# Level 1's convolution over the text: from diagonal matmuls and shifted multiply-adds to one Toeplitz matmul per channel

### Which function is being tuned?

```python
c_t = attn_mean @ V ; c_t = c_t * text_mask          # top-32 attention, mean over 4 heads
x = layernorm(x_text, g_norm_in, b_norm_in)
scale_in, shift_in = split(c_t @ W_film_in + b_film_in)
x = x * (1 + mod_gate * scale_in) + mod_gate * shift_in          # input film
y = s4d(x)      # per channel d: y[n] = sum_{m<=n} K[d, n-m] x[m] + x[n] * D_skip[d], 64 tokens
scale_out, shift_out = split(c_t @ W_film_out + b_film_out)
y = y * (1 + mod_gate * scale_out) + mod_gate * shift_out        # output film
xt = x_text + y                                                  # then layernorm, FFN, layernorm
```

### Which lines change?

The convolution becomes, for each channel d, one product with a 64 x 64 Toeplitz matrix T_d[m, n] = K[d, n-m], in token layout: tokens m of a sequence on the partitions as the contraction. The upper and the lower 64 partitions hold the two sequences of a tile, so each channel has two matmuls, each of 64 x 64 weights and 16 moving columns (the 16 tiles), on the upper left and the lower right quarter of the array.

More of the change, by code:

```diff
@@ L1095, with stage_l1_attention @@
 TAKEN = -3e38
-def stage_l1_attention(core, film_ctxT, modT):
+def stage_l1_attention(core, film_ctxT, mod, film, toeplitz, lags):
     nc = core.nc
@@ L1200, in body @@
                         weigh(t - 1)
+                    if t == 0:
+                        pe.wait_ge(toeplitz.lags_ready, 1)
+                        film.spread_on_tensor(pe, p_film)
+                    if has(t, -2):
+                        film.on_tensor(pe, p_film, t - 2)
+                pe.transpose(p_film[:, 1, 0:D], core.padded_kernel[:], core.ident[:]).then_inc(toeplitz.turned, 1)
                 keys_input(0)
@@ L1271, in normed @@
                 def normed(t):
[L1272 to L1275, removed]
+                    act.activation(xn[:], core.x[:, t, :], ACT.Identity, bias=minus[:, t:t + 1], scale=core.rstd[:, t:t + 1])\
+                        .then_inc(xn_ready, 1)
+                    act.activation(mod[:, t, :], core.x[:, t, :], ACT.Identity, bias=minus2[:, t:t + 1], scale=rstd2[:, t:t + 1])\
+                        .then_inc(film.normed_twice, 1)
                 def keys_input(t):
@@ L1385, in _ @@
             def _(pe):
[L1386 to L1412, removed]
-                    for i in range(TC):
[L1414 to L1419, removed]
+                def film_out(c):
+                    if c >= 2:
+                        pe.wait_ge(out_ready, 2 * (c - 1))
+                    for i in range(TC):
+                        t = c * TC + i
+                        last = pe.matmul(p_film[:, c % 2, i, :], film.film_ctxT[:, t * P:(t + 1) * P],
+                                         film.weights_out[:].rearrange("p n d -> p (n d)"), start=True, stop=True)
+                    last.then_inc(film_done, 1)
@@ L1421, in _ @@
+                for b in range(NC):
+                    convolved(b)
+                    if b < 2:
+                        film_out(b + 2)
             @block.scalar
             def _(act):
[L1423 to L1435, removed]
+                act.wait_ge(minus_ready, 1)
+                for t in range(NT):
+                    last = act.activation(z[:, t, :], core.x[:, t, :], ACT.Identity, bias=minus[:, t:t + 1], scale=core.rstd[:, t:t + 1])
+                    if t % TC == TC - 1:
+                        last.then_inc(z_ready, 1)
@@ L1493, in stage_l1_ffn @@
+                dve.wait_ge(stored, NC)
+                for t in range(NT):
+                    last = dve.bn_stats(stats[:, t, :], text.data[:, t, :])
+                last.then_inc(stats_ready, 1)
+                dve.wait_ge(stats_ready, 1)
+                for t in range(NT):
+                    last = dve.bn_aggr(text.mv[:, t, :], stats[:, t, :])
+                last.then_inc(stats_ready, 1)
+                dve.wait_ge(stats_ready, 2)
 def stage_l1_ffn(core, text, moe):
```

222 lines of the change are left out of this document (133 added, 89 removed).

### What did one profiled run look like?

How to read it: one execution, slowest core, us unless ns; L and a number is a source line. 1 busy time by engine, 2 the same in 40 slices (tenths; PEclk the granted TensorE clock), 3 DMA queues, 4 the chain that set the end, 5 groups by cost and what they waited for, 6 DMA issues and landing times. The chain is left out here.

```text
span 1217.1 us, 20836 instructions
## 1 busy us (share of the span) xinstructions
PE 802.9 (66%) x7404; PEld 586.4 (48%) x7404; DVE 819.1 (67%) x2428; ACT 408.8 (34%) x752; POOL 384.7 (32%) x483
## 2 busy tenths in 40 slices
PE   4884687477776964915759926644979999932232
PEld 2563343255553863604448923513567787730121
DVE  4997476688885995565458855666535565558985
ACT  4885531323222102303222214231544444422220
POOL 2444898123234022031724420001002221213553
PEclk9998798555557966955579975775979999985555
DMA  8300000000000004000154420000000000000000
GB/s 315 137 2 2 1 0 1 1 1 1 1 1 0 1 1 75 12 0 33 50 158 154 162 93 1 1 1 0 1 1 3 2 2 3 2 1 1 9 9 18
DMA packets 23014, 38.22 MB, mean 31 GB/s; under 512 B 2514, under 2 KB 13235, under 8 KB 22308
## 3 DMA queue, kind: packets, MB, share of 16 engines
q1 hardware_dynamic: 20644, 32.24, 8.3%
q0 software_dynamic: 2272, 4.69, 1.2%
HBM read 18.37 MB, written 8.33 MB: 22 GB/s over the span
## 5 line engine op out<-in xcount | busy, mean ns | idle before, releaser
L360 ACT ACT_TABLE_LOAD x9 | 11.5, 1283 | 163.7 <-PEq L150 163.7
L2921 POOL TENSOR_TENSOR l3x_probs<-l3x_E,l3x_inv 128x1024 f32<-128x1024 f32 x16 | 30.9, 1933 | 103.6 <-DVE l3x_inv L2960 103.6
L2946 DVE TENSOR_REDUCE l3x_top<-l3x_p_s 128x8 f32<-128x512 f32 x32 | 20.6, 685 | 59.5 <-PE l3x_p_s L2792 59.5
L1935 POOL DMA_INDIRECT moe_replies<-l1gb_inbox x39 | 37.9, 972 | 58.7 <-DVE l1gb_inbox L2070 54.5
L1459 DVE SCALAR_TENSOR_TENSOR l1m_yT<-l_modT,s4d_kernel,l1m_yT 128x1008 f32<-128x1008 f32 (+26 forms) x54 | 52.1, 1045 | 0.0
L1981 PE MATMUL l1gb_p_h<-l1gb_xT,l1gb_w_now 128*128 128x128 f32 x312 | 44.2, 286 | 7.6 <-issue 5.3
L2024 ACT ACTIVATE l1gb_hidden<-l1gb_hidden 128x512 f32<-128x512 f32 x39 | 24.6, 631 | 72.6 <-DVE l1gb_hidden L2056 67.0
L1402 PE MATMUL l1m_p_conv<-l_modT,l1m_diag 128*128 128x288 f32 (+35 forms) x288 | 46.7, 323 | 2.3 <-DVE l1m_yT L1449 2.3
L671 POOL TENSOR_TENSOR l0x_kspread<-l0x_kT,l0x_groupmask 128x512 f32<-128x512 f32 x32 | 32.7, 1042 | 48.7 <-ACT l0x_kT L598 48.7
L915 PE MATMUL l0f_p_h<-l0f_hpad,l0f_taps 128*128 128x512 f32 x96 | 47.5, 644 | 0.1
L1402 PEld LDWEIGHTS l1m_p_conv<-l_modT,l1m_diag 128*128 128x128 f32 x288 | 44.1, 204 | 6.6 <-DVE l1m_yT L1449 3.1
(11 more groups left out here) (648 smaller groups left out, 2553.1 us busy)
## 6 DMA issues: line engine op xcount, KB each, us to landing
l1gb_w_now<-params_l1w SPq DMA_DIRECT2D x39, 256.0 KB, 2.3
params_l1w<-in_l1w SPq DMA_DIRECT2D x2, 2048.0 KB, 12.2
moe_slots<-l1f_blank SPq DMA_DIRECT2D x1, 2535.0 KB, 15.9
l1gb_inbox<-moe_slots SPq DMA_DIRECT2D x9, 260.0 KB, 5.3
params_l3x<-in_l3x SPq DMA_DIRECT2D x1, 2048.0 KB, 22.0
l1g_rows<-moe_replies SPq DMA_DIRECT2D x8, 256.0 KB, 5.3
params_l2x<-in_l2x SPq DMA_DIRECT2D x1, 1028.5 KB, 16.2
x<-in_x SPq DMA_DIRECT2D x4, 256.0 KB, 4.1
```

Of the source, the lines that this page charges most:

```text
L1935: pool.indirect_dma_start(moe.replies[:, :], bass.IndirectOffsetOnAxis(inbox[:, j, D:D + 1].bitcast(I32), 0), outbox[:, j, :], None).then_ ...
L2921: pool.tensor_tensor(Pn[:], E[:], wide(inv[:].rearrange("p a j -> p j a").unsqueeze(3), [P, J, 2, S]), ALU.mult)\
```

### How long did it take before?

| | |
|---|---|
| median of 3 runs | 1216.51 us (1213.11 to 1216.75) |
| profiled execution | 1219.08 us, its span 1217.1 us |
| busy in the span | TensorE 802.9 us (66%), VectorE 819.1 (67%), ScalarE 408.8 (34%), GpSimd 384.7 (32%) |
| mean granted TensorE clock | 0.761 |

### What did the forecast say?

The prediction saw the attention bound by a ring through GpSimd, TensorE, ScalarE and VectorE, and the mix by busy TensorE and VectorE. Mix -44.1 plus attention +28.9 gave -15.2 us, so 1201 us; own range 1193 to 1211, with rivals 1184 to 1234.

### Did it help?

Run time went down by 1.5%.

The kernel after the change takes **1198.73 us** in the median of 4 runs (1195.89 to 1199.12), the kernel before in runs beside it 1214.81 (1212.26 to 1216.75): ratio 0.9849, 95% interval 0.983 to 0.9868, so 1.5% faster. Forecast was 1201. Behind the mix the program takes 749.4 us, before 749.1.

The account below looks back on a forecast made before the run.

Parts of the forecast that it names:

- Attention: Attention stage: GpSimd waits for the film's copy before `probs`, 1.8 us more in each of 14 tiles plus 3.7 behind: +28.9 us.
- a slow tile: Attention tile at the slow pace: 8.61 us before the change plus 1.8, claimed to take 10.4 us.
- The tail: Behind the attention's last context: the film and modulation of tile 15 have no cover, 3.7 us.
- The rival that GpSimd's idleness covers the modulation: Attention: the modulation finds room in GpSimd's idle time, only 3.7 us is paid, total 1176 us; chance 0.07.
- Matrix load: 64 DMA loads of the convolution's matrix during the attention: taken as hidden before the convolution wants it, costing nothing.
- the two-engine case: Matrix load: each load runs on two DMA engines at 20.2 GB/s each, 104 us in all, landing at 341.
- Mix: Stage behind the attention: films, convolution, end and hand-overs sum to 50.8 us instead of 94.9, 44.1 less.
- Output film: Start of the mix: two film chunks, 16 records of 256 columns at half clock, 7.2 us.
- the convolution's price per record: Convolution in the mix: 0.056 us per record at half clock, 512 records, given as 28.4 us.
- The quarters part: Convolution: two array quarters used instead of four in level 3's scores, so twice the time per record, 0.056 us.
- Weights that cost twice: Convolution's weight loads: 512-byte gaps double the record to 0.111 us, convolution 57 us, total 1229 us; chance 0.26.
- Full clock in the convolution: Convolution at full clock takes 16.5 us instead of 28.4, film chunks between 3.2 less, total 1186 us; chance 0.14.

### Why was the prediction right, and where it was right by luck?

- **Attention, +28.9 predicted, +25.0 measured.** The mechanism is the one named: the wait for the copy ahead of `probs`, 2.2 us late as worked out, the wait for `best` gone, a slow tile of 10.38 us against 10.4. Over 15 steps the pace costs 15 x (9.81 - 8.29) = 22.8 us where the step said 25.2: the 1.8 of a slow tile was charged to all 14, and it is 1.6 on average. Of what the mix gave, the attention took back 25.0 of 45.4, a little over half and not two thirds. The tail: 395.3 - 391.3 = 4.0 against 0.3 before (end of the stage in the earlier trace rows), 3.7 as forecast. The way up to the first context is 1.5 us shorter than before (22.1 against 23.6), so the start indeed cost nothing. The modulation put elsewhere (8.22 us per tile) shows that it was the wait that was paid for and not the work.
- **The rival that GpSimd's idleness covers the modulation** did not hold for this order, but the idleness is real: with the film made early it covers all of it.
- **Matrix load, nothing.** Right; it was faster than the two-engine case of that step, 76 us (4.19 MB at 55 GB/s) instead of 104, since an engine brought 27 GB/s with these 32-KB rows and not the 20.2 that the earlier trace rows gave. The Trainium skill ("DMA: Bandwidth & Descriptors", section "Why a DMA increments its semaphore by 16 and not by 1") takes the largest number up to 16 that divides the slowest dimension of both sides: two engines, one and sixteen for the shapes here. The trace agrees: a share of 0.13 for two partitions, 0.06 for one, 1.01 for 64.
- **Mix, -44.1 predicted, -45.4 measured.** Output film 5.7 instead of 7.2 (part of it at full clock), its two later chunks 7.4 instead of 6.8, convolution 28.7 instead of 28.4, tail 5.9 instead of 6.4, hand-overs as said.
- **The step that was right by luck** is the convolution's price per record. It said 0.056 us because of the half clock, and that gaps cost nothing. The quarters part holds (0.108 on one quarter, 0.056 on two). But the first block had the full clock for most of its time (0.87 in its window, 0.50 and 0.62 in those of the later blocks), and gained nothing from it:

```profile
406.00:407.00 1.00, 1.00 (x23) 1.00 (x22) 1.00 0.00 0
407.00:408.00 1.00, 1.00 (x24) 1.00 (x22) 0.61 0.00 0
408.00:409.10 1.10, 1.10 (x22) 1.03 (x20) 0.50 0.00 0
```

  In these windows of L1516 (the kernel after) the clock falls from 1.00 to 0.50, and as many records pass as before. With gaps, 0.056 is a floor at either clock; without them the half clock leads to 0.053 to 0.056, close to the same number. Two causes with one price: the trace before, in which no matmul reads with gaps, could not tell them apart.
- **Two rivals, each half true.** *Weights that cost twice* is right that the gaps cost, at full clock (0.056 against 0.030, 1.9 times), and wrong about the total: the record never cost 0.111, since 0.056 was already the price with gaps. *Full clock in the convolution* (1186) is near what the kernel becomes without gaps, 1184.8, though its convolution takes 18.7 us and not 16.5, since the clock falls in it; with gaps no clock could have brought it. The Trainium skill ("Advanced Engine Details and Errata", section "Memory Cachelines") asks for two hits per line of 16 bytes. The runs agree for weights at the clock of 1.00 (0.056 against 0.030), hardly for weights at 0.50 (0.056 against 0.053 to 0.056), and not for the 16 moving columns behind neighbouring weights (3.91 us a block with and without gaps).
- **The total is closer than its parts.** The two stages gave 25.0 - 45.4 = -20.4 us between the profiled runs, where the prediction had -15.2: 3.9 too much in the attention, 1.3 too little in the mix. That 1201 and 1198.7 still lie 2.3 apart is partly chance, as the profiled run of the kernel after is 2.8 us under its median.
- **Two slips of the working.** 512 x 0.056 is 28.7 and not 28.4. And 144 diagonal matmuls and 54 multiply-adds are those of the whole convolution: the window from 390.7 to 437.7 holds 261 of the 288 records and 48 of the 54 operations, and the rest come behind it. Neither moves the forecast by more than 0.3 us.

### What carries over to other kernels?

Here work in an idle engine's time was free once nothing it waited for was produced late in the loop. So give such work input that is a whole turn old, or make the input earlier, and look at what stands behind its wait in the queue. When two limits give the same price, as the half clock and the weights' gaps here, a sum that fits proves neither; compare the same instruction at two clocks in one trace, and lay weights out so that neighbouring columns are neighbours in memory.

### What did the runs show of the hardware?

- Weights of 64 columns 512 bytes apart cost 0.056 us per f32 record on two alternating quarters at granted clock 1.00 and at 0.50 alike, and 0.108 on one quarter at 0.69 and 0.50 alike. Neighbouring ones cost 0.030 at 1.00 and 0.053 to 0.056 at 0.50.
- TensorE was busy all through the convolution's blocks in every run, yet its clock fell inside them: from 1.00 to 0.50 first in the first block with gaps (in the kernel after it is back at 1.00 from about 424 to 428 and falls again), near the end of the third with weights read without, in the second where both reads were contiguous.
- An engine of the DMA brought 27 GB/s with rows of 32 KB for one or two engines, and 210 / 16 = 13 GB/s each with all 16 at work on rows of that length, in loads of 64 partitions.
